# Two score banks in strict turn, and outputs gathered in two banks in turn

## The diff under test

The scores use `ps_b` alone, bank `k % 2`. The plan and its waits are gone. Unit u gathers its outputs in `ps_m` (even) or `ps_o` (odd), and the transposes go to the bank that is not gathering. The last step's two `pv` halves of a unit stand in the usual places instead of together; the copy of the outputs follows the fourth exponential of the next unit's first step instead of the second; the transpose of the outputs is at step 1 instead of 2; VectorE takes one maxima reduction ahead of the split of the maxima. Twelve instead of ten lead maxima run inside the first layer, from place 0 of block 5.

```diff
-O_STEP = 2
+O_STEP = 1
...
-EARLY_MAX = {(5, 2): 0, (5, 3): 1, (6, 0): 2, (6, 1): 3, (6, 2): 4, (6, 3): 5, (7, 0): 6, (7, 1): 7, (7, 2): 8, (7, 3): 9}
+EARLY_MAX = {(n, place): 4 * (n - 5) + place for n in (5, 6, 7) for place in range(4)}
...
-        score_banks = [ps_b[0], ps_b[1], ps_m]
+        score_banks = [ps_b[0], ps_b[1]]
+        out_banks = [ps_m, ps_o]
+        def out_bank(u):
+            return out_banks[u % 2]
...
-                        if s == 0 and k == 1 and u > 0:
+                        if s == 0 and k == GH - 1 and u > 0:
                             copy_o(u - 1)
...
+                        if ahead:
+                            maxima(v, v_half, (s + LEAD) % STEPS, 0)
                         if s == M_STEP and not (last and half == 1):
                             upper_max(u + 1, g + half, 1 - half)
                             lower_max(u + 1, 1 - half)
                         if ahead:
-                            maxima(v, v_half, (s + LEAD) % STEPS, 0)
                             maxima(v, v_half, (s + LEAD) % STEPS, 1)
...
             def scores_b(u, c, half, s, k):
-                bank, free, behind = scores[u, s, k]
-                if free > 0:
-                    pe.wait_ge(exp_done, free)
-                if behind == "outputs":
-                    pe.wait_ge(rows_written, u)
-                if behind == "maxima":
-                    pe.wait_ge(m_rows_ready, u + 2)
+                count = GH * (STEPS * u + s) + k
+                if count >= 2:
+                    pe.wait_ge(exp_done, count - 1)
...
-                pe.matmul(score_banks[bank][:, :], k_stack[rows, c, a, s * P:(s + 1) * P],
+                pe.matmul(score_banks[k % 2][:, :], k_stack[rows, c, a, s * P:(s + 1) * P],
...
-                    if s == 0 and past(u):
-                        pe.wait_ge(o_copied, u)
+                    if s == 0:
+                        pe.wait_ge(m_rows_ready, u + 1)
...
-                elif part == 0:
-                    for both in range(2):
-                        pv(u - 1, (u - 1) // 2, c, STEPS - 1, both)
+                else:
+                    pv(u - 1, (u - 1) // 2, c, STEPS - 1, part)
...
             def transpose_o(w):
...
-                else:
-                    pe.wait_ge(exp_done, third_free["outputs", w + 1])
-                    pe.wait_ge(m_rows_ready, w + 2)
+                bank = out_bank(w) if w < LAST else ps_m
...
             def transpose_max(v, v_half):
...
-                else:
-                    pe.wait_ge(exp_done, third_free["maxima", v - 1])
...
-                pe.transpose(m_psum, nmax[:, v_half].rearrange("p j a t -> p (j a t)"),
+                pe.transpose(m_psum(v), nmax[:, v_half].rearrange("p j a t -> p (j a t)"),
```

More of the change, by code:

```diff
@@ L94, in step_order @@
     return LONE_ORDER if u == LAST or u == LAST - 1 and s >= STEPS - LEAD else ORDER
[L97 to L125, removed]
 def past(count):
@@ L210, in macaron, with o_psum, m_psum @@
         pairs = [(ps_a[0][:, 0, :], ps_a[0][:, 1, :]), (ps_b[0][:, :], ps_b[1][:, :])]
-        score_banks = [ps_b[0], ps_b[1], ps_m]
+        score_banks = [ps_b[0], ps_b[1]]
+        out_banks = [ps_m, ps_o]
+        def out_bank(u):
+            return out_banks[u % 2]
+        def o_psum(w):
+            bank = out_bank(w) if w < LAST else ps_m
+            return bank[:, :].rearrange("p (q h c) -> p q h c", q=BT, h=GH)
+        def m_psum(v):
+            return out_bank(v)[0:GH * BT, 0:P]
         def attT_bank(n):
@@ L218, in proj_bank @@
             return ps_a[0][:, n % 2, :] if n < NBLK - 1 else ps_o[:, :]
-        m_psum = ps_m[0:GH * BT, 0:P]
-        o_psum = ps_m[:, :].rearrange("p (q h c) -> p q h c", q=BT, h=GH)
         x_loaded = [sem(f"x_loaded{i}") for i in range(3)]
@@ L284, in macaron @@
         block = ctx.enter_context(nc.Block())
-        scores, third_free = plan_scores()
         @block.sync
@@ L513, in copy_o @@
                     act.wait_ge(o_transposed, u)
-                act.copy(o_sb[:, :], ps_o[:, :]).then_inc(o_copied, 1)
+                act.copy(o_sb[:, :], out_bank(u)[:, :]).then_inc(o_copied, 1)
             def unit(u, half):
@@ L526, in unit @@
                             act.wait_ge(pv_done, g - 1)
-                        act.activation(probs[:, s % 2, h, :], score_banks[scores[u, s, k][0]][:, :], ACT.Exp,
+                        act.activation(probs[:, s % 2, h, :], score_banks[k % 2][:, :], ACT.Exp,
                                        scale=SCALE_QK).then_inc(exp_done, 1)
-                        if s == 0 and k == 1 and u > 0:
+                        if s == 0 and k == GH - 1 and u > 0:
                             copy_o(u - 1)
@@ L630, in upper_max @@
                     dve.wait_ge(m_loaded[v_half][1], 16 * HALVES * v_group)
-                dve.tensor_copy(m_rows[:, v_half, 0, :], m_psum).then_inc(m_upper_done, 1)
+                dve.tensor_copy(m_rows[:, v_half, 0, :], m_psum(v)).then_inc(m_upper_done, 1)
             def lower_max(v, v_half):
                 dve.wait_ge(m_upper_done, v + 1)
-                dve.tensor_tensor(m_rows[:, v_half, 1, :], m_psum, m_rows[:, v_half, 0, :].bitcast(F32),
+                dve.tensor_tensor(m_rows[:, v_half, 1, :], m_psum(v), m_rows[:, v_half, 0, :].bitcast(F32),
                                   ALU.subtract).then_inc(m_rows_ready, 1)
@@ L643, in write_rows @@
                     dve.wait_ge(stored, 16 * stored_by(BATCH - 1))
-                dve.reciprocal(o_inv[:, :, :], o_psum[:, :, :, DH]).then_inc(inv_done, 1)
+                dve.reciprocal(o_inv[:, :, :], o_psum(w)[:, :, :, DH]).then_inc(inv_done, 1)
                 dve.wait_ge(inv_done, w + 1)
@@ L647, in write_rows @@
                 dst = att[:, t0:t0 + BT, e0:e0 + GH * DH]
-                dve.tensor_tensor(dst.rearrange("p q (h e) -> p q h e", h=GH), o_psum[:, :, :, 0:DH],
+                dve.tensor_tensor(dst.rearrange("p q (h e) -> p q h e", h=GH), o_psum(w)[:, :, :, 0:DH],
                                   o_inv[:, :, :].unsqueeze(3).broadcast_to((P, BT, GH, DH)),
@@ L699, in _ @@
                 lead_max(i)
-                if i == 12:
+                if i == 14:
                     split_lower(NBLK - 2)
-                if i == 16:
+                if i == 17:
                     split_lower(NBLK - 1)
@@ L944, in pv @@
                     pe.wait_ge(exp_done, GH * (STEPS * u + s + 1))
-                    if s == 0 and past(u):
-                        pe.wait_ge(o_copied, u)
+                    if s == 0:
+                        pe.wait_ge(m_rows_ready, u + 1)
                 cols = slice(part * UQ // 2, (part + 1) * UQ // 2)
                 for h in range(GH):
-                    mm = pe.matmul(ps_o[VW * h:VW * h + DH + 1, cols], v_all[:, g // BG * KT + s, g % BG * GH + h, :],
+                    mm = pe.matmul(out_bank(u)[VW * h:VW * h + DH + 1, cols], v_all[:, g // BG * KT + s, g % BG * GH + h, :],
                                    probs[:, s % 2, h, cols],
@@ L970, in transpose_o @@
                     pe.wait_ge(xT_copied, T_INDEX[3, 1] + 1)
-                else:
-                    pe.wait_ge(exp_done, third_free["outputs", w + 1])
-                    pe.wait_ge(m_rows_ready, w + 2)
+                bank = out_bank(w) if w < LAST else ps_m
                 for t in range(BT):
-                    mm = pe.transpose(ps_m[:, t * P:(t + 1) * P], o_sb[:, t * P:(t + 1) * P], ident[:, :])
+                    mm = pe.transpose(bank[:, t * P:(t + 1) * P], o_sb[:, t * P:(t + 1) * P], ident[:, :])
                 mm.then_inc(o_transposed, 1)
@@ L1002, in _ @@
             pe.wait_ge(hid_done, CH * NBLK)
-            lead_max(len(EARLY_MAX))
+            lead_max(12)
             pe.wait_ge(v_copied, NBLK - 2)
             down(NBLK - 1, NBLK - 1)
-            lead_max(len(EARLY_MAX) + 1)
+            lead_max(13)
             transpose_xn(2, NBLK - 2)
-            lead_max(len(EARLY_MAX) + 2)
+            lead_max(14)
             last_qk(NBLK - 2)
             last_v(NBLK - 2)
-            lead_max(len(EARLY_MAX) + 3)
-            lead_max(len(EARLY_MAX) + 4)
+            lead_max(15)
+            lead_max(16)
             transpose_xn(2, NBLK - 1)
@@ L1015, in _ @@
             fill(BLK)
-            lead_max(len(EARLY_MAX) + 5)
             last_qk(NBLK - 1)
-            lead_max(len(EARLY_MAX) + 6)
             transpose_max(0, 0)
+            lead_max(17)
             last_v(NBLK - 1)
-            lead_max(len(EARLY_MAX) + 7)
+            lead_max(18)
             pe.wait_ge(v_copied, NBLK)
-            for i in range(len(EARLY_MAX) + 8, LEAD_TILES):
+            for i in range(19, LEAD_TILES):
                 fill(FILL)
```

## The computation

```python
scores = jnp.einsum('bnhd,bmhd->bhnm', q, k) / jnp.sqrt(jnp.float32(HEAD_DIM))
attn = jax.nn.softmax(scores, axis=-1)
out = jnp.einsum('bhnm,bmhd->bnhd', attn, v).reshape(b, n, EMBED)
...
x = x + 0.5 * ffn(layernorm(x)); x = x + attention(layernorm(x)); x = x + 0.5 * ffn(layernorm(x))
```

## Where the time went without the edit

| what | value |
|---|---|
| time, median of 3 runs | 874.83 us (874.75 to 874.88) |
| the profiled execution | 874.98 us, span 873.2 us |
| TensorE (PE) busy | 862.0 us, 99% |
| VectorE (DVE) busy | 746.1 us, 85% |
| ScalarE (ACT) busy | 631.7 us, 72% |
| one exponential, 128x512 (L527) | 597 ns mean, 1024 of them |
| one maxima reduction, 128x1024 (L622) | 1217 ns mean, 512 of them |
| first matmul of `down` in block 5 of the first layer (L822) | starts at 61.98 us |
| waits of score matmuls' weight loads (L936) for ScalarE, 200 to 700 us | 16.4 us in 48 waits |

### Its profile

How to read it: one execution, slowest core, us unless ns; L and a number is a source line. 1 busy time by engine, 2 the same in 40 slices (tenths; PEclk the granted TensorE clock), 3 DMA queues, 4 the chain that set the end, 5 groups by cost and what they waited for, 6 DMA issues and landing times.

```text
span 873.2 us, 17877 instructions
## 1 busy us (share of the span) xinstructions
PE 862.0 (99%) x7230; PEld 378.5 (43%) x7230; DVE 746.1 (85%) x977; ACT 631.7 (72%) x1157; POOL 66.6 (8%) x116
## 2 busy tenths in 40 slices
PE   8999999999999999999999999999999999999998
PEld 6665543333333333333333333333333333354665
DVE  4667799999999999999999999999999999945543
ACT  2343248888888888888888888888888888866231
POOL 4765210000000000000000000000000000001100
PEclk9999999999999999999999999999999999999999
DMA  5135332020202020202011110102020200000011
GB/s 147 66 96 179 124 121 51 3 50 2 51 2 50 2 50 3 51 5 48 17 36 26 26 38 15 44 9 50 2 50 2 51 2 2 3 3 1 25 37 36
DMA packets 17389, 34.34 MB, mean 39 GB/s; under 512 B 3212, under 2 KB 10380, under 8 KB 15260
## 3 DMA queue, kind: packets, MB, share of 16 engines
q1 hardware_dynamic: 17308, 33.21, 14.3%
HBM read 19.79 MB, written 12.58 MB: 37 GB/s over the span
## 4 chain that ended last, share of the span: by engine, by line
PE 90%; ACT 4%; SPq 2%; DMA 1%; POOL 1%; DVE 1%; issue 1%; POOLq 0%; DVEq 0%
PE ps_a L918 33%; PE ps_o L949 32%; PE ps_b L936 4%; PE ps_o L822 4%; PE ps_a L809 3%; PE ps_a L813 3%; PE ps_m L975 2%; ACT o_sb L514 2%; ACT probs L527 2%; PE ps_b L839 1%; PE ps_b L809 1%; PE ps_b L813 1%; DMA q_stack<-xn 1%; PE ps_m L805 1%; PE ps_a L1044 1%; PE ps_m L987 1%
## 5 line engine op out<-in xcount | busy, mean ns | idle before, releaser
L622 DVE TENSOR_REDUCE nmax<-ps_a 128x1 f32<-128x1024 f32 x512 | 605.6, 1217 | 16.5 <-PE ps_a L918 14.0
L527 ACT ACTIVATE probs<-ps_b 128x512 f32<-128x512 f32 x739 | 416.8, 597 | 87.5 <-PE ps_b L936 57.4
L918 PE MATMUL ps_a<-k_stack,q_stack 33*128 33x512 f32 x1024 | 363.7, 441 | 0.8
L949 PE MATMUL ps_o<-probs,v_all 128*9 128x256 f32 x4096 | 311.1, 381 | 0.0
L936 PE MATMUL ps_b<-q_stack,k_stack 35*128 35x512 f32 x739 | 305.2, 453 | 2.9 <-ACT probs L527 0.2
L918 PEld LDWEIGHTS ps_a<-k_stack,q_stack 33*128 33x128 f32 x1024 | 152.2, 184 | 206.2 <-DVE nmax L622 147.5
L527 ACT ACTIVATE probs<-ps_m 128x512 f32<-128x512 f32 x285 | 169.8, 596 | 18.8 <-PE ps_m L936 5.3
L936 PEld LDWEIGHTS ps_b<-q_stack,k_stack 35*128 35x128 f32 x739 | 123.4, 184 | 28.7 <-ACT probs L527 26.7
L949 PEld LDWEIGHTS ps_o<-probs,v_all 128*9 128x9 f32 x4096 | 64.0, 88 | 165.7 <-issue 89.3
L936 PE MATMUL ps_m<-q_stack,k_stack 35*128 35x512 f32 x285 | 126.5, 444 | 0.0
L415 POOL TENSOR_SCALAR ln_b<-ln_a 128x4 f32<-128x4 f32 (+1 forms) x18 | 4.2, 232 | 743.0 <-DVE ln_a L573 742.9
(11 more groups left out here) (74 smaller groups left out, 421.9 us busy)
## 6 DMA issues: line engine op xcount, KB each, us to landing
q_stack<-q_halves_scratch SPq DMA_DIRECT2D x64, 128.0 KB
k_stack<-k_halves_scratch SPq DMA_DIRECT2D x64, 128.0 KB
k_halves_scratch<-parts SPq DMA_DIRECT2D x9, 512.0 KB, 3.9
q_halves_scratch<-parts SPq DMA_DIRECT2D x14, 256.0 KB, 2.5
q_stack<-m_rows SPq DMA_DIRECT2D x128, 4.0 KB
out<-x SPq DMA_DIRECT2D x7, 256.0 KB, 2.3
k_halves_scratch<-parts SPq DMA_DIRECT2D x3, 256.0 KB, 3.1
k_halves_scratch<-parts SPq DMA_DIRECT2D x3, 192.0 KB, 4.7
```

The costliest lines, as they stand in the source:

```text
L527: act.activation(probs[:, s % 2, h, :], score_banks[scores[u, s, k][0]][:, :], ACT.Exp, scale=SCALE_QK).then_inc(exp_done, 1)
L622: dve.tensor_reduce(nmax[:, half, j, a, t:t + 1], (bank or ps_a[j])[:, :, :], AX.XY, ALU.max, negate=True).then_inc(max_done, 1)
L918: mm = pe.matmul((bank or ps_a[j])[:, kh, :], q_stack[rows, c, half, a, q0:q0 + P], k_stack[rows, c, a, kh * 512:(kh + 1) * 512], start=Tr ...
L949: mm = pe.matmul(ps_o[VW * h:VW * h + DH + 1, cols], v_all[:, g // BG * KT + s, g % BG * GH + h, :], probs[:, s % 2, h, cols], start=(s == ...
```

## Timing with the edit

Slower: a run takes 5.3% more time than it did.

The changed kernel takes 921.15 us (median of 4 runs, 920.46 to 922.4) against 874.86 us: a ratio of 1.0532, 95% interval 1.0519 to 1.0544, 46.3 us slower. The forecast of 899 us had the direction, but the time lies above its range, which ended at 912.

A forecast was written before the change was run, and what follows sets the result against it. TensorE, 99% busy, was taken to bound attention. Net +1.0 us for each of 31 units, taken as +20 to +30 us, and +1 us in the stage before gave 899 us, range 866 to 912.

The forecast's parts named there:

- the sum: Attention, per unit: 1.4 us for late score matmuls plus about 0.1 for the output copy, less 0.5 gained: net +1.0 us.
- discount: Attention: +1.0 us for each of 31 units taken as somewhat less, +20 to +30 us, because some slack absorbs it.
- TensorE bounds attention, and no wait is free: Attention: TensorE works 99% of the time, half a step takes 1.21 us; what counts is whether TensorE must wait.
- Late matmuls: Attention: second score matmul and its weight load wait for the exponential reading their bank; 13 x 0.11 = 1.4 us a unit.
- the later copy: Attention: the output copy, moved later, pushes the exponentials back once, about 0.1 us.
- Gains of 0.5 us a unit: Boundary of two units (3.97 us against 3.63) and maxima transpose (0.24 us wait): most goes, 0.5 us a unit.
- Net +1.0 us for each of 31 units: Attention: costs less gains per unit, in practice somewhat less: +20 to +30 us.
- The lead: Stage before attention: two more early maxima save 1 to 2 us, TensorE may stand 2 to 4 us; net +1 us.
- The rival: Attention: late matmuls absorbed as the load overlaps the first half's matmul, only gains left, 860 us; chance of faster 0.22.

The follow-up runs named there:

- the kernel with the table load: Changed kernel with ten lead maxima as before, exponentials cut to 384 of 512 columns, constant-column wait just ahead of the first exponentials: 1322.49 us median.

## Looking back

### Why the prediction was wrong

The kernel became 46.3 us slower (921.15 against 874.86 us), where +24 us was forecast (899 us, at most 912). The main cause is the one forecast: with only two score banks, the second score matmul of a half step can't load its weights until the exponential that still reads its bank has ended; in the traces the load starts 0.05 us after that end. With exponentials cut to 384 of 512 columns, and otherwise the changed attention and the old lead, the kernel took 867.5 us instead of 915.8; cut to 448 columns, 890.0. What failed is the size: the sum was too small per unit, it was then cut by a discount, and the new lead cost 5.4 us instead of 1. The Trainium skill, page "PSUM — Partial Sum Buffer", section "Summary: rules for kernel authors", tells kernel authors to aim matmuls at a different bank than the one being read; the trace agrees, and shows the price of having to wait instead: the three-bank plan, which mostly had a free bank, ran half steps of 1.21 us, and this one 1.33 us on average. Point by point:

- **TensorE bounds attention, and no wait is free.** Right. Half steps of 1.21 us became 1.41 to 1.45 and 1.21 to 1.24 in turn, and a unit went from 20.86 to 22.06 us.
- **Late matmuls: 0.11 us in each of 13 of a unit's 16 half steps, the three behind a transpose being spared, 1.4 us a unit; and 0.1 us for the later copy.** Right in kind, too small. A late one costs 0.2 to 0.24 us, near the 0.23 reckoned, and the next comes on time, which makes the 0.11 us on average of the forecast; but no three half steps are spared. Behind the transposes at 400.18 and 409.41 us the next late loads come at 402.45 and 411.84, in the second half step each time. Eight of a unit's 16 half steps are late, 1.85 us, where 1.5 was forecast.
- **Gains of 0.5 us a unit, at the boundary of two units and at the maxima transpose, from the outputs' alternating banks.** Right, a little small: without the late half steps 22.06 - 1.85 = 20.21 us is left, 0.65 us below the old unit. With two score banks alone, and the outputs as before, a unit took 22.3 us at full clock, so the new output side does pay.
- **Net +1.0 us for each of 31 units, "in practice somewhat less, as some slack absorbs it: +20 to +30 us".** This step failed. The sum's own +31 us was cut to 25 with no row behind it, and the traces show no slack: TensorE was busy for 98% of the span and had 92% of the chain that ended last. Measured, +1.19 us in each of 30 units, 35.8 us, and another 5 us at the two ends of attention: 1.1 up to the maxima transpose of the first full unit (138.1 us with the old lead, 137.0 before), and 3.9 behind that of the last, of which 3.0 in the last unit, which has no maxima matmuls (29.7 us instead of 26.7). With the old lead put back alone the kernel took 915.76 us, against 874.86 before the change: attention costs 40.9 us.
- **The lead (two more maxima in the gaps of the first layer): "TensorE may stand 2 to 4 us. Net +1 us".** This step failed too. The stand was right (3.41 us), the net was not: the new lead costs 5.4 us (921.15 against 915.76). After the stand the granted clock was 0.51, and 24 matmuls of `down` took 5.38 us instead of 2.84, the maxima pair 1.22 instead of 0.73: 3.0 us that the sum did not have. In this profiled execution attention began 6.7 us later than with the old lead (first score matmul at 130.53 us against 123.87), and the stand and the clock make 6.4 of it. It had also entered the block 0.9 us later (61.33 against 60.41), so the shorter end gave back at most 0.7 us, less than the 1 to 2 forecast. The execution was the longest of its four (922.4 us), with a mean granted clock of 0.996; in the two of 920.5 us it was 0.998, so there the clock cost less than 3.0 us, which is not read from a trace.
- **The rival (the late matmuls are absorbed, 860 us).** It got a chance of 0.22 and did not happen. A row of the kernel before already spoke against it: a weight load that had waited 0.17 us for ScalarE started at 407.78, and its matmul at 407.79 with it, so nothing of such a load runs ahead.

Of the 22 us missed, 16 lie in attention (40.9 against 25: the discount 6, the sum of a unit 6, the two ends 4) and 4.4 in the lead (5.4 against 1); the rest, under 2 us, was rounded down in the forecast (25 + 1 became 24).

### What to carry to other kernels

A buffer that its reader leaves 0.1 us after the writer's own start costs more than 0.1 us when the writer's preload waits with it, and it costs it again in every second round: count the spare time from the end of the reader to the latest start of the preload that is still hidden (here about 0.24 us into the half step), not to the start of the work (0.34 us). Where the bounding engine is 98% busy, take no discount for slack that no row shows. Work moved forward into a gap must be checked against the landing of its operands, not against the gap alone; here TensorE stood for 3.4 us, and the lower clock behind that cost another 3.0 us.

### What the runs showed of the hardware

TensorE's granted clock had two levels in all stretches away from a change, 1.00 (2.4 GHz) and 0.50 (1.2 GHz). The Trainium skill, page "TensorE: Matmul & The Clock Gate", section "What's actually happening", says that the ratio takes only these two values; the traces agree (0.89, 0.63 or 0.57 only where a stretch holds a change).

Pauses came just ahead of falls. After one of 3.41 us, to 66.63 us, the clock was 0.51 and back at 1.0 from 73 us. Two falls that lasted had only short pauses ahead of them. In the kernel with two score banks and the old output side it fell at about 217 us, 2 us after a pause of 0.29 us; in the one with the table load beside the first exponentials at about 126.4 us, after a pause of 0.51 us. Stretches of 25 us behind the falls show TensorE busy for 24.68 to 25.00 us, and the clock still at 0.50 to 0.57 (in the first kernel it came back to 1.0 for a few us at a time, as from 426 to 429 us, and fell again), for some 930 us in the first kernel and 1090 in the second, nearly to the end of attention. A pause alone does not decide it: the same boundary pause, 0.30 us at 193.06, passed without a fall one unit earlier, and one of four runs of the kernel with the table load kept its clock and took 869.2 us where the slowest took 1328.5. With the table load moved out of the way all four runs took 867.4 to 868.1 us, but these were on another chip. That the pause brings the fall was not tried by itself; what keeps the clock low on a busy engine stays open.
